# Moving the retention loop's key decay, its copy and the norm's scaling from VectorE to ScalarE, and the norm weight into the gate

## The chip, the cores and the metric

The kernel runs on all 8 cores of one Trainium2 chip. Each core takes one of the 8 sequences (2048 tokens of 1024 features) and computes the whole layer for it; the cores exchange nothing. The metric is the device time of the slowest core, in microseconds (us). Three runs of the kernel before gave 3813.51, 3819.28 and 3826.0 us; the median is 3819.28 us.

## The reference

One transformer layer: a modulated layer norm, gated linear attention with 4 heads (256 key and 512 value channels each), then a second modulated norm and a mixture of 8 experts of which 2 count for each token. What matters for this change is the attention's end and its recurrence:

```python
S_new = jnp.exp(blast)[:, :, 0, :, None] * S + jnp.einsum('bhtd,bhte->bhde', kdec, vi)
o = o * jax.lax.rsqrt(jnp.mean(o * o, axis=-1, keepdims=True) + EPS) * rms_w
gate = jax.nn.silu(x @ Wg.T)
return o.reshape(B, N, DV) * gate @ Wout.T
```

`rms_w` has 512 values, one for each value channel of a head, and is the same for all heads. So the product `o_norm * rms_w * gate` can be formed in any order.

## The kernel before, in words

The attention part works on four slabs of 512 tokens (`for s in range(NSLAB)`). In each slab come, in this order: the layer norm; the log decays; the q and k projections; the value projection and the gate projection; the chunk loop; the output projection. After all slabs the expert part runs (L782 and L803 are its two matmuls), and the change doesn't touch it.

**The two projections** (L537 to L563) form the values into `vslab` and the gate into `gslab`. Each has 8 weight chunks, and each chunk 4 tiles of 128 tokens by 256 channels, so 32 tiles per slab: eight matmuls (L547) sum one tile in one of four PSUM banks. VectorE evicts a value tile (L554); ScalarE evicts a gate tile and applies Silu (L560).

**The chunk loop** goes over 4 blocks of 128 tokens and, inside, over the 4 heads: 16 turns per slab, 64 in all. One turn, in the order in which it is written:

- TensorE: queries times the old state (L577), queries times keys (L583); VectorE masks the result (L588); TensorE multiplies it with the values (L591). The output of the turn is now in PSUM bank `p4`.
- For the two halves of the keys: a decay by the factor of the chunk's end (L597, VectorE, into `kdecf_sb`) and a transpose (L601, TensorE). Both halves are known to the dependency tracker as one buffer, so the second decay waits for the first transpose. VectorE copies the transposed keys from PSUM to `kdect_sb` (L605).
- TensorE multiplies keys and values (L608, two matmuls); VectorE updates the two halves of the state (L616 in the first block, L620 later); ScalarE copies the state as bf16 into `S_bf` (L624).
- The norm: ScalarE squares `p4` (L627), VectorE sums along the row (L629), ScalarE takes the root (L631), VectorE the reciprocal (L634); VectorE multiplies `p4` by it and by `rmswbc`, the broadcast `rms_w` (L636), and then by the gate (L640).
- TensorE transposes the gated output (L649) and VectorE copies it to `ogbuf` (L653). These stand at the start of the next turn, ahead of its L577.

Every engine works through its own instructions in the written order. A small class (`Sched`) records for every operation the buffers that it reads and writes, and makes it wait on semaphores for earlier operations on other engines, and on its own for VectorE and ScalarE. The buffers are tracked by name: `gslab` is one buffer as a whole, and a PSUM bank counts as written even by its readers.

Of the kernel before, what the change touches and what calls it, by code (L numbers as in the profile page):

```python
# [8 lines left out]
AF = mybir.ActivationFunctionType  # L9
ALU = mybir.AluOpType  # L10
AX = mybir.AxisListType
# [138 lines left out]
def build_program(core_b):  # L150
# [29 lines left out]
    with contextlib.ExitStack() as st:  # L180
# [13 lines left out]
        scratch = sb("scratch", [128, 512], F32)  # L194
# [6 lines left out]
        rmswbc = sb("rmswbc", [128, HV], BF16)  # L201
# [8 lines left out]
        redc = sb("redc", [128, 8], F32)  # L210
# [17 lines left out]
        p4 = ps("p4", [128, 512], F32)  # L228
        p5 = ps("p5", [128, 512], F32)
        pT = ps("pT", [128, 1024], BF16)  # L230
# [9 lines left out]
        def buf(nm):  # L240
            if nm not in B:
                B[nm] = Buf(nm)
            return B[nm]
# [8 lines left out]
        def V(fn, reads=(), writes=(), deps=()):  # L252
            return sch.op("vector", fn, reads, writes, deps)

        def C(fn, reads=(), writes=(), deps=()):
            return sch.op("scalar", fn, reads, writes, deps)
# [4 lines left out]
        def G(fn, reads=(), writes=(), deps=()):  # L261
# [11 lines left out]
            writes=[buf("xT")])  # L273
# [199 lines left out]
        for s in range(NSLAB):  # L473
# [66 lines left out]
            for half, wdram_, dstbuf, dstb, actf in (  # L540
                    (0, wvT_d, vslab, bv, None), (1, wgT_d, gslab, bgt, AF.Silu)):
                for nv in range(8):
                    wb, wbb = stream_wvg_chunk(wdram_, nv, 8, 256)
                    for t4 in range(4):
                        pbk, pbf = vg_pool[(nv * 4 + t4) % 4]
                        for k in range(8):
                            T(lambda e, k=k, t4=t4, wb=wb, pbk=pbk: e.matmul(  # L547
                                pbk[:, 0:256],
                                hbuf[:, k * 512 + t4 * 128: k * 512 + t4 * 128 + 128],
                                wb[:, k * 256:(k + 1) * 256],  # L550
                                start=(k == 0), stop=(k == 7)),
                                reads=[wbb, bh], writes=[pbf])
                        if actf is None:
                            V(lambda e, nv=nv, t4=t4, pbk=pbk, dstbuf=dstbuf: e.tensor_copy(  # L554
                                out=dstbuf[:, t4 * 2048 + nv * 256: t4 * 2048 + (nv + 1) * 256],
                                in_=pbk[:, 0:256]),
                                reads=[pbf], writes=[dstb])
                        else:
                            C(lambda e, nv=nv, t4=t4, pbk=pbk, dstbuf=dstbuf, actf=actf:
                              e.activation(  # L560
                                  out=dstbuf[:, t4 * 2048 + nv * 256: t4 * 2048 + (nv + 1) * 256],
                                  in_=pbk[:, 0:256], func=actf),
                                reads=[pbf], writes=[dstb])  # L563
            wvg_pool[0] = [wvg[:, 0:2048], wvg[:, 2048:4096]]
            bwvg_pool[0] = [bwvg[0], bwvg[1]]
            pend_tr = []
            for t4 in range(4):
# [3 lines left out]
                for h in range(NH):  # L571
# [22 lines left out]
                        reads=[batm, bv], writes=[pb["p4"]])  # L594
                    for j in (0, 1):
                        T_eb = eblastT[:, (2 * h + j) * 16 + tau: (2 * h + j) * 16 + tau + 1]
                        V(lambda e, j=j, qcols=qcols, T_eb=T_eb: e.tensor_single_scalar(  # L597
                            out=kdecf_sb[:, j * 128:(j + 1) * 128],
                            in_=kd_sb[:, qcols[j]:qcols[j] + 128], scalar=T_eb, op=ALU.mult),
                            reads=[bk[2 * h + j], beb], writes=[bkdecf])  # L600
                        T(lambda e, j=j: e.transpose(  # L601
                            pT[:, j * 128:(j + 1) * 128], kdecf_sb[:, j * 128:(j + 1) * 128],
                            identb),
                            reads=[bkdecf, buf("consb")], writes=[pb["pT"]])
                    V(lambda e: e.tensor_copy(out=kdect_sb[:, :], in_=pT[:, 0:256]),  # L605
                      reads=[pb["pT"]], writes=[bkdect])
                    for j, pbk, pbf in ((0, p2, pb["p2"]), (1, p3, pb["p3"])):
                        T(lambda e, j=j, h=h, pbk=pbk, vt=vt: e.matmul(  # L608
# [3 lines left out]
                    for j, pbk, pbf in ((0, p2, pb["p2"]), (1, p3, pb["p3"])):  # L612
# [11 lines left out]
                    C(lambda e, h=h: e.copy(out=S_bf[:, h * 1024:(h + 1) * 1024],  # L624
                                            in_=S[:, h * 1024:(h + 1) * 1024]),
                      reads=[bS[h]], writes=[bSbf[h]])
                    C(lambda e: e.activation(out=scratch[:, :], in_=p4[:, :], func=AF.Square),  # L627
                      reads=[pb["p4"]], writes=[bscr])
                    V(lambda e: e.reduce_sum(out=redc[:, 0:1], in_=scratch[:, :], axis=AX.X),  # L629
                      reads=[bscr], writes=[bredc])  # L630
                    C(lambda e: e.activation(out=redc[:, 1:2], in_=redc[:, 0:1], func=AF.Sqrt,  # L631
                                             scale=cfl[:, 4:5], bias=cfl[:, 0:1]),
                      reads=[bredc, buf("cfl")], writes=[bredc])
                    V(lambda e: e.reciprocal(out=redc[:, 2:3], in_=redc[:, 1:2]),  # L634
                      reads=[bredc], writes=[bredc])
                    V(lambda e: e.scalar_tensor_tensor(  # L636
                        out=scratch[:, :], in0=p4[:, :], scalar=redc[:, 2:3],
                        in1=rmswbc[:, :], op0=ALU.mult, op1=ALU.mult),
                        reads=[pb["p4"], bredc, buf("rmswbc")], writes=[bscr])
                    V(lambda e, h=h, gt=gt: e.tensor_tensor(  # L640
                        out=gt[:, h * 512:(h + 1) * 512], in0=scratch[:, :],
                        in1=gt[:, h * 512:(h + 1) * 512], op=ALU.mult),
# [272 lines left out]
```

How the kernel before makes its waits and increments, by code:

```python
                    def body(eng, ename=ename, ops=ops):  # L132
                        waited = {}
                        for i, (fn, dd, wkey) in enumerate(ops):
                            for e2, _k2 in sorted(dd):
                                tgt = opsem[e2][dd[(e2, _k2)]]
                                assert tgt is not None, (ename, i, e2, _k2)
                                k, v = tgt
                                if waited.get(k, 0) < v:
                                    eng.wait_ge(sems[k], v)
                                    waited[k] = v
                            inst = fn(eng)
                            mysem = opsem[ename][i]
                            if mysem is not None:
                                inst.then_inc(sems[mysem[0]], incof[ename])
```

## Time and profile before

| | |
|---|---|
| median of three runs | 3819.28 us |
| the profiled execution's own time | 3816.79 us |
| its span on the slowest core (core 1) | 3815.2 us |
| TensorE, VectorE, ScalarE busy, of the span | 70%, 27%, 18% |
| median spans of the two dies | 3802.4 and 3801.2 us |

The profile is one execution, on the slowest core. An engine's busy share is a mean over stages that differ; what a change does inside the chunk loop is read from the loop's own stretch and from the order of time in one turn. A row of the timeline has start, duration, engine, line, operation, output and inputs, and in brackets how long the engine was idle before and what released it.

### The profile page before, as it was taken

The page shows a single profiled execution, that of the slowest core. Times are in us where ns is not written, and L with a number is a line of the kernel's source. Part 1 is how long each engine was busy: PE and PEld are TensorE (multiplying, and loading weights), DVE is VectorE, ACT ScalarE, POOL GpSimd, SP SyncE. Part 2 cuts the span into 40 slices and gives each one's busy share as a digit, 9 for nine tenths or more (in the row PEclk, how much of TensorE's full clock was granted, in tenths as well). Part 3 has the DMA queues.
Part 4 walks back from the last instruction along what each step waited for, and adds up shares of the span by engine and source line. Part 5 has one row for each costly group of instructions (what it writes and reads, how often), then busy time and mean ns, then how long its engine had stood idle before and what let it go on. Part 6 is the DMA issues. An engine that isn't in the chain of part 4 may idle for free.

```text
span 3815.2 us, 36972 instructions; the slowest of 8 cores (3791.6 to 3815.2 us)
## 1 busy us (share of the span) xinstructions
PE 2676.7 (70%) x12923; PEld 1253.3 (33%) x12923; DVE 1038.6 (27%) x1961; ACT 686.3 (18%) x1136; POOL 266.5 (7%) x463
## 2 busy tenths in 40 slices
PE   1563367335733584354999999999739999999997
PEld 0251125112511152111444444444314444444443
DVE  0314431443234323443211221122341122112121
ACT  0311131112111212122122111221121221112210
POOL 0110011001100010000000000000000000000000
PEclk9885588557855786576999999999859999999998
DMA  9460045103610261020444444444204344443445
GB/s 207 69 92 4 3 63 93 19 0 49 109 20 0 45 108 25 0 42 12 77 67 72 77 67 72 72 71 79 45 6 80 62 75 67 71 81 64 72 72 138
DMA packets 84361, 233.48 MB, mean 61 GB/s; under 512 B 7851, under 2 KB 8236, under 8 KB 82006
## 3 DMA queue, kind: packets, MB, share of 16 engines
q0 software_dynamic: 82400, 214.09, 34.2%
q1 hardware_dynamic: 1782, 17.03, 1.2%
q8 instruction: 109, 1.79, 0.2%
q14 instruction: 70, 0.57, 0.0%
HBM read 436.76 MB, written 8.39 MB: 117 GB/s over the span
## 4 chain that ended last, share of the span: by engine, by line
PE 64%; DVE 14%; DMA 9%; issue 7%; ACT 4%; DVEq 1%; ACTq 0%; POOL 0%; POOLq 0%
PE p L782 22%; PE p L803 22%; PE p L547 7%; PE p L667 3%; DMA bigbuf<-wmod 3%; DVE S L620 2%; PE p L467 2%; DMA wvg<-w2t 2%; DMA vslab<-w1t 1%; PE p L577 1%; DVE scratch L636 1%; DMA ogbuf<-WvTt 1%; DMA ogbuf<-WgTt 1%; DVE gslab L640 1%; DVE redc L629 1%
## 5 line engine op out<-in xcount | busy, mean ns | idle before, releaser
L803 PE MATMUL p<-bigbuf,wvg 128*128 128x512 bf16 x4096 | 897.9, 381 | 46.6 <-DVE bigbuf L793 35.5
L782 PE MATMUL p<-hbuf,vslab 128*128 128x512 bf16 x4096 | 902.4, 383 | 13.7 <-DMA vslab<-w1t 7.8
L803 PEld LDWEIGHTS p<-bigbuf,wvg 128*128 128x128 bf16 x4096 | 401.5, 98 | 543.0 <-issue 75.1
L782 PEld LDWEIGHTS p<-hbuf,vslab 128*128 128x128 bf16 x4096 | 402.3, 99 | 510.1 <-issue 43.8
L789 ACT ACTIVATE bigbuf<-p 128x512 bf16<-128x512 f32 x512 | 305.7, 597 | 1458.8 <-PE p L782 1420.0
L812 DVE SCALAR_TENSOR_TENSOR xTsb<-p,modc,xTsb 128x512 f32<-128x512 f32 x256 | 180.4, 746 | 752.8 <-PE p L803 752.8
L793 DVE TENSOR_TENSOR bigbuf<-bigbuf,vslab 128x1024 bf16<-128x1024 bf16 x256 | 177.2, 692 | 756.4 <-ACT bigbuf L789 756.4
L649 PE MATMUL pU<-consb,gslab 128*128 128x128 bf16 x256 | 37.5, 300 | 406.3 <-DVE gslab L640 406.3
L547 PE MATMUL p<-ogbuf,hbuf 128*128 128x256 bf16 x1024 | 148.7, 316 | 108.7 <-DMA ogbuf<-WvTt 55.0
L649 PEld LDWEIGHTS pU<-consb,gslab 128*128 128x128 bf16 x256 | 22.2, 126 | 460.0 <-issue 460.0
L772 POOL DMA_DIRECT2D vslab<-w1t x128 | 90.3, 708 | 1074.0 <-PE p L782 1038.5
L624 ACT CAST S_bf<-S 128x1024 bf16<-128x1024 f32 x64 | 66.8, 1044 | 539.9 <-DVE S L620 512.3
L547 PEld LDWEIGHTS p<-ogbuf,hbuf 128*128 128x128 bf16 x1024 | 114.3, 113 | 140.7 <-issue 113.2
L402 POOL DMA_DIRECT2D wvg<-w2t x128 | 68.3, 536 | 876.0 <-PE p L803 840.5
L547 PE MATMUL p<-wvg,hbuf 128*128 128x256 bf16 x1024 | 114.4, 272 | 3.6 <-DMA wvg<-WvTt 3.4
L667 PE MATMUL p<-ogbuf,hbuf 128*128 128x512 bf16 x408 | 97.8, 392 | 25.4 <-DVE xTsb L672 23.4
L547 PEld LDWEIGHTS p<-wvg,hbuf 128*128 128x128 bf16 x1024 | 100.0, 98 | 16.9 <-issue 5.4
L620 DVE SCALAR_TENSOR_TENSOR S<-S,eblastT,p 128x512 f32<-128x512 f32 x120 | 89.6, 746 | 56.3 <-PE p L608 50.0
L415 ACT ACTIVATE vslab<-xTsb 128x512 bf16<-128x512 f32 x64 | 37.6, 622 | 339.4 <-PE p L422 191.3
L467 PE MATMUL p<-hbuf 128*128 128x512 bf16 x408 | 96.2, 391 | 0.2 <-DMA hbuf<-WqTt 0.2
L554 DVE CAST vslab<-p 128x256 bf16<-128x256 f32 x128 | 54.3, 424 | 133.2 <-PE p L547 132.9
L608 PE MATMUL p<-vslab,bigbuf 128*128 128x512 bf16 x128 | 63.0, 593 | 34.8 <-DVE bigbuf L605 34.8
(129 smaller groups left out, 1548.3 us busy)
## 6 DMA issues: line engine op xcount, KB each, us to landing
vslab<-w1t POOLq DMA_DIRECT2D x128, 512.0 KB, 5.4
wvg<-w2t POOLq DMA_DIRECT2D x128, 512.0 KB, 5.5
hbuf<-WoutTt POOLq DMA_DIRECT2D x51, 256.0 KB, 4.8
bigbuf<-wmod POOLq DMA_DIRECT2D x8, 1536.0 KB, 16.5
wvg<-WvTt POOLq DMA_DIRECT2D x16, 512.0 KB, 9.4
ogbuf<-WvTt POOLq DMA_DIRECT2D x16, 512.0 KB, 6.2
wvg<-WgTt POOLq DMA_DIRECT2D x16, 512.0 KB, 9.4
ogbuf<-WgTt POOLq DMA_DIRECT2D x16, 512.0 KB, 5.4
```

Source lines behind the costliest of these rows:

```text
L402: G(lambda e: e.dma_start(out=dst[:, :].rearrange("p (kt m) -> p kt m", kt=kt), in_=dram4[ci]), writes=[bb])
L467: T(lambda e, k=k, wb=wb, pbank=pbank: e.matmul(pbank[:, :], wb[:, k * 128:(k + 1) * 128], hbuf[:, k * 512:(k + 1) * 512], start=(k == 0), ...
L547: T(lambda e, k=k, t4=t4, wb=wb, pbk=pbk: e.matmul(pbk[:, 0:256], hbuf[:, k * 512 + t4 * 128: k * 512 + t4 * 128 + 128], wb[:, k * 256:(k ...
L620: V(lambda e, scol=scol, pbk=pbk, T_eb=T_eb: e.scalar_tensor_tensor(out=S[:, scol:scol + 512], in0=S[:, scol:scol + 512], scalar=T_eb, in1 ...
L624: C(lambda e, h=h: e.copy(out=S_bf[:, h * 1024:(h + 1) * 1024], in_=S[:, h * 1024:(h + 1) * 1024]), reads=[bS[h]], writes=[bSbf[h]])
L667: T(lambda e, kk=kk, k=k, wb=wb: e.matmul(p0[:, :], wb[:, k * 128:(k + 1) * 128], ogbuf[:, kk * 512:(kk + 1) * 512], start=(kk == 0), stop ...
L772: G(lambda e, e_i=e_i, m2=m2, wb=wb: e.dma_start(out=wb.rearrange("p (mm kt m) -> p mm kt m", mm=2, kt=8), in_=w1_d[e_i * 16 + m2 * 2: e_i ...
L782: T(lambda e, k=k, n2=n2, mi=mi, wb=wb, pbk=pbk: e.matmul(pbk[:, :], wb[:, mi * 1024 + k * 128: mi * 1024 + (k + 1) * 128], hbuf[:, k * 10 ...
L789: C(lambda e, m=m, n2=n2, pbk=pbk: e.activation(out=bigbuf[:, m * 1024 + n2 * 512: m * 1024 + (n2 + 1) * 512], in_=pbk[:, :], func=AF.Gelu ...
L793: V(lambda e, m=m: e.tensor_tensor(out=bigbuf[:, m * 1024: (m + 1) * 1024], in0=bigbuf[:, m * 1024: (m + 1) * 1024], in1=gate_bc[:, 0:1024 ...
L803: T(lambda e, k=k, n2=n2, wb=wb, pbk=pbk: e.matmul(pbk[:, :], wb[:, k * 128:(k + 1) * 128], bigbuf[:, k * 1024 + n2 * 512: k * 1024 + n2 * ...
L812: V(lambda e, md=md, tc0=tc0, pbk=pbk, sx=sx: e.scalar_tensor_tensor(out=xT[:, md * N + tc0: md * N + tc0 + 512], in0=pbk[:, :], scalar=mo ...
```

## The change

Four things are done in the loop, and one in the gate projection.

1. The decay of the keys (L597) and the copy of the transposed keys (L605) go from VectorE to ScalarE.
2. The sum of squares is the accumulator output of the Square itself; the VectorE reduction (L629) goes.
3. The scaling by the reciprocal (L636) goes to ScalarE, as an Identity with the reciprocal as its per-row scale. It doesn't multiply by `rms_w` any more.
4. Instead, a new VectorE multiplication by `rms_w`, in place, follows each gate tile's Silu. There are 32 of them per slab, 128 in all.

```diff
+                            V(lambda e, nv=nv, t4=t4, dstbuf=dstbuf: e.tensor_tensor(
+                                out=dstbuf[:, t4 * 2048 + nv * 256: t4 * 2048 + (nv + 1) * 256],
+                                in0=dstbuf[:, t4 * 2048 + nv * 256: t4 * 2048 + (nv + 1) * 256],
+                                in1=rmswbc[:, (nv % 2) * 256: (nv % 2) * 256 + 256],
+                                op=ALU.mult),
+                                reads=[dstb, buf("rmswbc")], writes=[dstb])
...
-                        V(lambda e, j=j, qcols=qcols, T_eb=T_eb: e.tensor_single_scalar(
+                        C(lambda e, j=j, qcols=qcols, T_eb=T_eb: e.mul(
                             out=kdecf_sb[:, j * 128:(j + 1) * 128],
-                            in_=kd_sb[:, qcols[j]:qcols[j] + 128], scalar=T_eb, op=ALU.mult),
+                            in_=kd_sb[:, qcols[j]:qcols[j] + 128], mul=T_eb),
...
-                    V(lambda e: e.tensor_copy(out=kdect_sb[:, :], in_=pT[:, 0:256]),
+                    C(lambda e: e.copy(out=kdect_sb[:, :], in_=pT[:, 0:256]),
...
-                    C(lambda e: e.activation(out=scratch[:, :], in_=p4[:, :], func=AF.Square),
-                      reads=[pb["p4"]], writes=[bscr])
-                    V(lambda e: e.reduce_sum(out=redc[:, 0:1], in_=scratch[:, :], axis=AX.X),
-                      reads=[bscr], writes=[bredc])
+                    C(lambda e: e.activation(out=scratch[:, :], in_=p4[:, :], func=AF.Square,
+                                             accum_out=redc[:, 0:1]),
+                      reads=[pb["p4"]], writes=[bscr, bredc])
...
-                    V(lambda e: e.scalar_tensor_tensor(
-                        out=scratch[:, :], in0=p4[:, :], scalar=redc[:, 2:3],
-                        in1=rmswbc[:, :], op0=ALU.mult, op1=ALU.mult),
-                        reads=[pb["p4"], bredc, buf("rmswbc")], writes=[bscr])
+                    C(lambda e: e.activation(out=scratch[:, :], in_=p4[:, :], func=AF.Identity,
+                                             scale=redc[:, 2:3]),
+                      reads=[pb["p4"], bredc], writes=[bscr])
```

The order of ScalarE's instructions before, from the end of the q and k projections of the third slab to the end of the first turn of its chunk loop (L560 is the Silu, L624 to L631 the turn; the bracket names the engines whose semaphores the instruction waits on, "scalar" being its own):

```order
L510 ACTIVATE bigbuf<-p,cfl 128x512 [waits sem_tensor,sem_vector]
L513 ACTIVATE bigbuf<-p,cfl 128x512 [waits sem_scalar,sem_vector]
L560 ACTIVATE gslab<-p 128x256 [waits sem_tensor]
L560 ACTIVATE gslab<-p 128x256 [waits sem_scalar,sem_tensor] x31
L624 CAST S_bf<-S 128x1024 [waits sem_tensor,sem_vector]
L627 ACTIVATE scratch<-p 128x512 [waits sem_tensor]
L631 ACTIVATE redc<-redc,cfl 128x1 [waits sem_vector]
```

The same stretch of ScalarE now (every line number past the new multiplication is higher: L603 is the decay, L611 the copy, L633 the Square, L641 the Identity):

```order
L510 ACTIVATE bigbuf<-p,cfl 128x512 [waits sem_tensor,sem_vector]
L513 ACTIVATE bigbuf<-p,cfl 128x512 [waits sem_scalar,sem_vector]
L560 ACTIVATE gslab<-p 128x256 [waits sem_tensor]
L560 ACTIVATE gslab<-p 128x256 [waits sem_tensor,sem_vector] x31
L603 ACTIVATE bigbuf<-bigbuf,eblastT 128x128
L603 ACTIVATE bigbuf<-bigbuf,eblastT 128x128 [waits sem_scalar,sem_tensor]
L611 COPY bigbuf<-pT 128x256 [waits sem_tensor]
L630 CAST S_bf<-S 128x1024 [waits sem_vector]
L633 ACTIVATE scratch,redc<-p 128x512
L636 ACTIVATE redc<-redc,cfl 128x1 [waits sem_scalar]
L641 ACTIVATE scratch<-p,redc 128x512 [waits sem_vector]
```

Three instructions of a turn have become seven. The root waits for ScalarE itself and no longer for VectorE, and from the second gate tile on each Silu waits for VectorE.

VectorE before, one turn of the loop's later blocks (L588 is the mask, L653 the copy to `ogbuf`):

```order
L588 TENSOR_TENSOR bigbuf<-p,consb 128x128 [waits sem_tensor]
L597 TENSOR_SCALAR bigbuf<-bigbuf,eblastT 128x128
L597 TENSOR_SCALAR bigbuf<-bigbuf,eblastT 128x128 [waits sem_tensor,sem_vector]
L605 COPY bigbuf<-pT 128x256 [waits sem_tensor]
L620 SCALAR_TENSOR_TENSOR S<-S,eblastT,p 128x512 [waits sem_tensor]
L620 SCALAR_TENSOR_TENSOR S<-S,eblastT,p 128x512 [waits sem_tensor,sem_vector]
L629 TENSOR_REDUCE redc<-scratch 128x1 [waits sem_scalar]
L634 RECIPROCAL redc<-redc 128x1 [waits sem_scalar]
L636 SCALAR_TENSOR_TENSOR scratch<-p,redc,rmswbc 128x512 [waits sem_vector]
L640 TENSOR_TENSOR gslab<-scratch,gslab 128x512 [waits sem_vector]
```

VectorE now, from the evictions of the value projection of the first slab to the gating in its first turn (L564 is the new multiplication, L594 the mask, L622 the first block's state):

```order
L554 CAST vslab<-p 128x256 [waits sem_tensor]
L554 CAST vslab<-p 128x256 [waits sem_tensor,sem_vector] x31
L564 TENSOR_TENSOR gslab<-gslab,rmswbc 128x256 [waits sem_scalar] x32
L594 TENSOR_TENSOR bigbuf<-p,consb 128x128 [waits sem_consb,sem_tensor]
L622 COPY S<-p 128x512 [waits sem_tensor]
L622 COPY S<-p 128x512 [waits sem_tensor,sem_vector]
L639 RECIPROCAL redc<-redc 128x1 [waits sem_scalar]
L644 TENSOR_TENSOR gslab<-scratch,gslab 128x512 [waits sem_scalar]
```

In a turn VectorE keeps the mask, the two state updates, the reciprocal, the gating and the copy to `ogbuf`. The 32 multiplications stand ahead of the first turn's mask. TensorE's order is unchanged.

## Rows read from the trace of the kernel before

**Rows 1.** The page: its span, and the chain that ended last, by engine.
```profile
span 3815.2 us, 36972 instructions; the slowest of 8 cores (3791.6 to 3815.2 us)
PE 64%; DVE 14%; DMA 9%; issue 7%; ACT 4%; DVEq 1%; ACTq 0%; POOL 0%; POOLq 0%
```
**Rows 2.** Second slab's chunk loop: PE, PEld, DVE, ACT, POOL busy; clock, DMA, GB/s.
```profile
680.00:862.00 182.00, 54.88 (x199) 19.91 (x199) 81.79 (x172) 33.17 (x51) 0.00 (x0) 0.50 0.00 0
```
**Rows 3.** One turn of the chunk loop in order of time.
```profile
710.71 0.59 PE L649 MATMUL pU<-consb,gslab 128*128 128x128 bf16 x4 [6.24 <-DVE gslab L640]
...
712.68 0.24 DVE L597 TENSOR_SCALAR bigbuf<-bigbuf,eblastT 128x128 bf16<-128x128 bf16 x1
...
712.91 0.59 PE L591 MATMUL p<-vslab,bigbuf 128*128 128x512 bf16 x1 [0.55 <-DVE bigbuf L588]
...
713.28 0.31 PE L601 MATMUL pT<-consb,bigbuf 128*128 128x128 bf16 x1
713.78 0.26 DVE L597 TENSOR_SCALAR bigbuf<-bigbuf,eblastT 128x128 bf16<-128x128 bf16 x1 [0.86 <-PE pT L601]
...
714.18 0.27 PE L601 MATMUL pT<-consb,bigbuf 128*128 128x128 bf16 x1 [0.58 <-DVE bigbuf L597]
714.55 0.29 DVE L605 COPY bigbuf<-pT 128x256 bf16<-128x256 bf16 x1 [0.52 <-PE pT L601]
...
714.99 1.01 PE L608 MATMUL p<-vslab,bigbuf 128*128 128x512 bf16 x2 [0.54 <-DVE bigbuf L605]
...
717.37 1.04 ACT L624 CAST S_bf<-S 128x1024 bf16<-128x1024 f32 x1 [8.72 <-DVE S L620]
718.32 0.59 ACT L627 ACTIVATE scratch<-p 128x512 f32<-128x512 f32 x1
719.01 0.69 DVE L629 TENSOR_REDUCE redc<-scratch 128x1 f32<-128x512 f32 x1 [1.73 <-ACT scratch L627]
719.79 0.39 ACT L631 ACTIVATE redc<-redc,cfl 128x1 f32<-128x1 f32 x1 [0.88 <-DVE redc L629]
720.28 0.17 DVE L634 RECIPROCAL redc<-redc 128x1 f32<-128x1 f32 x1 [0.58 <-ACT redc L631]
720.55 0.75 DVE L636 SCALAR_TENSOR_TENSOR scratch<-p,redc,rmswbc 128x512 f32<-128x512 f32 x1
721.40 0.69 DVE L640 TENSOR_TENSOR gslab<-scratch,gslab 128x512 bf16<-128x512 f32 x1
...
722.24 0.59 PE L649 MATMUL pU<-consb,gslab 128*128 128x128 bf16 x4 [6.24 <-DVE gslab L640]
```
**Rows 4.** Groups by line and shape: count, busy us, mean ns; idle before, releasers.
```profile
L793 DVE TENSOR_TENSOR bigbuf<-bigbuf,vslab 128x1024 bf16<-128x1024 bf16 x256 | 177.2, 692 | 756.4 <-ACT bigbuf L789 756.4
...
L560 ACT ACTIVATE gslab<-p 128x256 bf16<-128x256 f32 x128 | 49.2, 384 | 126.6 <-PE p L547 124.8
...
L415 ACT ACTIVATE vslab<-xTsb 128x512 bf16<-128x512 f32 x64 | 37.6, 622 | 339.4 <-PE p L422 191.3 <-DVE modc L328 104.8 <-DVE xTsb L672 42.2
...
L513 ACT ACTIVATE bigbuf<-p,cfl 128x512 bf16<-128x512 f32 x32 | 22.0, 687 | 4.3
...
L734 ACT ACTIVATE gsc<-gsc 128x1 f32<-128x1 f32 x16 | 3.2, 203 | 19.9 <-DVE gsc L731 19.9
```
**Rows 5.** Second slab's gate projection, one run of TensorE between two waits for weights.
```profile
648.23 6.41 PE L547 MATMUL p<-ogbuf,hbuf 128*128 128x256 bf16 x32 [6.61 <-DMA ogbuf<-WgTt]
654.47 7.15 PE L547 MATMUL p<-wvg,hbuf 128*128 128x256 bf16 x64
661.46 3.66 PE L547 MATMUL p<-ogbuf,hbuf 128*128 128x256 bf16 x32
```
**Rows 6.** The same run on ScalarE: one gate tile's Silu at full rate.
```profile
660.85 0.38 ACT L560 ACTIVATE gslab<-p 128x256 bf16<-128x256 f32 x1 [0.49 <-PE p L547]
```
**Rows 7.** First slab: the last Silu and the first mask of the chunk loop.
```profile
287.18 0.38 ACT L560 ACTIVATE gslab<-p 128x256 bf16<-128x256 f32 x1 [0.49 <-PE p L547]
287.30 0.29 DVE L588 TENSOR_TENSOR bigbuf<-p,consb 128x128 bf16<-128x128 f32 x1 [47.19 <-PE p L583]
```

## The prediction, made before the changed kernel ran

> **What bounds the kernel now.** I read the page first. The chain that ended last belongs to TensorE for 64% and to VectorE for only 14% [rows 1]. Most of the 64% is the expert part, which the change leaves alone. So I went on to the stretch that the diff touches. In the second slab's chunk loop TensorE is busy 54.88 of 182 us, VectorE 81.79, ScalarE 33.17, and no data is moved; TensorE's granted clock is 0.50, its lower level [rows 2]. No engine is full. That is the picture of a chain of short steps that hand over to each other, and such a chain is priced step by step, not by an engine's busy sum.
>
> The timeline of one turn shows the chain [rows 3]. From one set of output transposes (L649) to the next it is 722.24 - 710.71 = 11.53 us. There are 64 turns, so the loop is worth 64 x 11.53 = 738 us, a little less in the first block of the first slab. The reader should follow who ends last at each hand-over: first TensorE with L591; then transpose, decay, transpose, copy; keys times values; the state update; on ScalarE the cast L624 and right behind it the Square L627; then the norm, VectorE and ScalarE in turn, down to the gating L640, for which TensorE waited 6.24 us. A microsecond saved or added on this chain is a microsecond of the turn.
>
> **The change, part by part, in one turn.** Durations come from the profiled execution, whose own time is 3816.79 us; the sum is made against that. The median of the three runs is 2.5 us higher.
>
> *First decay.* Before, it runs at 712.68 for 0.24 us, while TensorE is busy with L591 from 712.91; the first transpose stands behind L591 and starts at 713.28 [rows 3]. So the decay was hidden. Now it stands behind the Identity of the turn before on ScalarE, which ends before the gating starts, over 2 us earlier than its transpose can start. Worth nothing either way; the cover is L591 and the output transposes. If that cover were gone it would cost a ScalarE pass, 0.40 us below.
>
> *Second decay.* It waits for the first transpose and the second transpose waits for it, so it is on the chain: 0.26 us on VectorE [rows 3]. On ScalarE I build it from rows. A 128x256 eviction takes 384 ns [rows 4] and a 128x512 Square 0.59 us [rows 3]: 0.81 ns for each further element, so 128 elements from PSUM would be 0.28 us. The same kind of pass from SBUF is 622 ns, 0.03 more; one with a per-row operand is 687 ns, 0.09 to 0.10 more [rows 4]. Together 0.40 us: **+0.15** with rounding. The bounds are 0.28 (if neither addition holds) and 0.40: +0.02 to +0.15. I take the upper end, because the operand is per row and the data lies in SBUF.
>
> *Copy of the transposed keys.* 0.29 us on VectorE [rows 3] against 384 ns for the same size on ScalarE [rows 4]: **+0.09**. The handoffs from TensorE to ScalarE and back I take as equal to those with VectorE. Two pairs of them change engine; 0.05 us for each of the two, either way, is my estimate of the uncertainty, half of the 0.1 us that each handoff of the norm chain shows [rows 3]: -0.10 to +0.10.
>
> A rule of the Trainium skill speaks against these two moves. "ScalarE: Activation LUTs", in its rules for kernel authors, tells to put multiplications on VectorE, since that engine is up to about three times as fast per element in bf16. The rows agree in sign: by them the two moves cost 0.24 us a turn, 15 us over 64 turns. The same page (what a table load costs) gives 186 ns plus 0.833 ns per element, and 93 ns for each per-row operand, which is my estimate of 386 ns for the decay and 399 ns for the copy; the sum below would change by less than 0.02 us a turn.
>
> *The sum of squares.* From the start of the Square to the start of the root it is 719.79 - 718.32 = 1.47 us: Square 0.59, handover, reduction 0.69, handover [rows 3]. What remains is Square, a handover of 0.10 (ScalarE waits for its own result), and whatever it costs to hand out the accumulator. No row shows that. From below it is nothing: 0.69 us in all, a gain of 0.78. From above I take the reduction itself, 0.69: then the gain is 0.09. The nearest row is the smallest ScalarE instruction of the kernel, one value per row, 203 ns [rows 4]; the other candidate is the root with two per-row operands, 0.39 [rows 3]. I take 0.20: 0.59 + 0.20 + 0.10 = 0.89, a gain of **-0.58**.
>
> *The scaling.* Start to start, L636 to L640, it is 721.40 - 720.55 = 0.85 us [rows 3]. The Identity reads the same bank with one per-row operand, which is the 687 ns form [rows 4], and hands over in 0.10: 0.78, **-0.07**. From reciprocal to scaling there was a wait of VectorE on itself (720.45 to 720.55); now it is a handover to ScalarE, which the turn shows at 0.09 (reduction end 719.70, root 719.79) [rows 3]. No change.
>
> What does not move: the cast L624 still stands ahead of the Square, the state update still ends last before it, and the gating is still what the output transposes wait for. VectorE loses work on this chain but was idle there.
>
> Sum of a turn: +0.15 + 0.09 - 0.58 - 0.07 = -0.41 us; 64 turns: **-26 us**.
>
> *The gate projection.* After the change each Silu waits for the multiplication of the tile before, because `gslab` is tracked as one buffer: Silu, handover, multiplication, handover become a loop of their own. The multiplication is not in the trace. A bf16 product of 1024 elements takes 692 ns [rows 4] and the product of 128 elements 0.29 us, though from PSUM [rows 7]. A tile of 256 elements takes no less than a quarter of 692 ns, 0.17 us, and no more than the whole, 0.69; I take the second row's 0.29, since it has a small tile's fixed part in it. Loop: 0.384 + 0.10 + 0.29 + 0.09 = 0.87 us. TensorE needs 0.38 + 0.49 = 0.87 us for a tile at its best [rows 6]. These are equal, so I expect no loss in the run: the four PSUM banks let TensorE be up to three tiles ahead, and after at most 16 tiles (128 matmuls) it waits more than 6 us for weights anyway [rows 5].
>
> What does show is the end. Behind the last Silu (287.18 + 0.38) stands the last multiplication, at about 287.66 to 287.95, and on VectorE ahead of the first mask, which ran at 287.30 [rows 7]. The mask moves by 0.65 to 0.7 us, once per slab: **+2.7 us** over four slabs, bounds 0 and, with a multiplication of 0.69, 4.4. All else that is queued behind it on VectorE waits for later results.
>
> Total: -26.2 + 2.7 = -23.5, so 3816.8 - 23.5 = **3793 us**. The end points: all steps at their good bounds give per turn +0.02 + 0.09 - 0.10 - 0.78 - 0.07 = -0.84, or -54 us; all at their bad bounds +0.15 + 0.09 + 0.10 - 0.09 - 0.07 = +0.18, or +12 us, and 4 more at the slab ends: +16. A multiplication of 0.69 us would make the loop of the gate projection 1.27 us and add 24 us, as the third rival works it out: +40. So 3763 to 3857 is possible if everything conspires.
>
> **The rivals.**
>
> *The accumulator is dear.* If handing it out costs 0.5 us instead of 0.20, the turn gains only 0.11 us, 7 us in all; with the slab ends -4: 3812 us, which can't be told from no change. For it: no row has this operation, and it must wait for the whole row to be summed. Against it: one value per row takes 203 ns otherwise [rows 4].
>
> *The handoffs favour ScalarE.* If the accumulator is free and the handovers between TensorE and ScalarE are 0.05 us shorter each way, the turn is -0.71 and the whole -45 + 3 = -42: 3774 us. For it: the second decay waits on VectorE for TensorE and then for VectorE itself, which may be two steps; against it: the decay then waits for two as well.
>
> *The gate projection becomes a lock-step, and the kernel slower.* If Silu, multiplication and their two waits take R us per tile instead of 0.87, TensorE is held back as soon as its lead of three tiles is used up. A slab has runs of 12 and 16 tiles between waits for weights (and one of 4, within the banks). The loss is 28 x (R - 0.87) - 2 x 2.6 us per slab. The gain of the loop, 26 us, is eaten at 6.5 us per slab, that is R = 1.29; from there on it decides. At R = 1.45 the loss is 11.0 us per slab, 44 in all, and the time 3816.8 - 26 + 44 = 3835 us. For it: the loop and the tile time are equal on paper, so any error goes straight to TensorE. Against it: it takes 0.4 us of error on four terms, of which only the multiplication lacks a row of its own size, and that one at its upper bound stops just short.
>
> **How the numbers follow.** The forecast, a gain between 12 and 38 us, gets 0.70; the dear accumulator (a gain below 11.5 us) 0.14; the favourable handoffs (over 38 us) 0.11; the lock-step 0.05. About 0.3%, 11.5 us, is what a measurement of this kernel can tell from no change. Faster: 0.70 + 0.11 = 0.81; the dear accumulator is mostly the same, 0.13, and one part of it slower; with the lock-step, slower is 0.06. The range for 8 in 10 leaves out most of the lock-step and the ends of the two others: 3777 to 3809 us. It takes in that the median stands 2.5 us over the profiled execution.
>
> **What would show it.** In the changed profile a turn should last 11.1 us. Right: the decay about 0.40 and the copy 0.38 us on ScalarE; root 0.9 us after the Square's start; Identity 0.68 us; the gating 0.1 us behind it; TensorE's wait for the gating down from 6.24 us. The 128 multiplications should be about 0.29 us each, with Silu starts still 0.87 us apart in a full run, and the first mask of a slab 0.65 us later than before against the last Silu. The forecast is wrong if the root follows the Square by more than 1.3 us, if the second transpose starts more than 0.3 us later against the first than the 0.90 us of before, or if TensorE waits for PSUM banks in the gate projection.

## The result, and the profile after

The changed kernel took 3787.03 us (median of ten runs) against 3819.36 us; the ratio is 0.9909, with a 95% interval from 0.9896 to 0.9922. In a second series it took 3782.37 us beside 3824.64 us, a ratio of 0.9883 (0.985 to 0.9917). So it is faster by about 1%, 35 to 45 us, where 24 were forecast with 3793 us. Some executions of most kernels here run with a lower granted clock on one die or both (0.757 to 0.772 on one die of the run of 4098.03 us, 0.841 to 0.845 on the other) and take longer; the ratios, and the two times given for the kernel with the norm before the cast, leave them out, which is why a median can stand higher than its ratio says.

The page's first line and its chain, by engine:

```profile
span 3799.0 us, 36786 instructions; the slowest of 8 cores (3752.3 to 3799.0 us)
PE 64%; DVE 10%; DMA 10%; ACT 8%; issue 6%; DVEq 0%; ACTq 0%; POOL 0%; POOLq 0%
```

VectorE has gone from 14% to 10% of the chain and ScalarE from 4% to 8% [rows 1]. The work on the chain has changed engine; that alone says nothing about its length. 160 us of the second slab's chunk loop, with the columns of [rows 2]:

```profile
675.00:835.00 160.00, 53.20 (x190) 19.18 (x191) 45.12 (x88) 54.48 (x116) 0.00 (x0) 0.50 0.00 0
```

No engine is full here either, and the granted clock is the same 0.50. VectorE's busy share fell from 45% [rows 2] to 28%, ScalarE's rose from 18% to 34%. One turn, in order of time (the start, the duration; the counterpart of [rows 3]):

```profile
718.11 0.58 PE L653 MATMUL pU<-consb,gslab 128*128 128x128 bf16 x4 [5.46 <-DVE gslab L644]
...
720.30 0.58 PE L597 MATMUL p<-vslab,bigbuf 128*128 128x512 bf16 x1 [0.54 <-DVE bigbuf L594]
720.68 0.31 PE L607 MATMUL pT<-consb,bigbuf 128*128 128x128 bf16 x1
721.09 0.40 ACT L603 ACTIVATE bigbuf<-bigbuf,eblastT 128x128 bf16<-128x128 bf16 x1 [3.63 <-PE pT L607]
721.64 0.26 PE L607 MATMUL pT<-consb,bigbuf 128*128 128x128 bf16 x1 [0.64 <-ACT bigbuf L603]
721.99 0.37 ACT L611 COPY bigbuf<-pT 128x256 bf16<-128x256 bf16 x1 [0.50 <-PE pT L607]
722.51 1.01 PE L614 MATMUL p<-vslab,bigbuf 128*128 128x512 bf16 x2 [0.61 <-ACT bigbuf L611]
723.20 1.60 DVE L626 SCALAR_TENSOR_TENSOR S<-S,eblastT,p 128x512 f32<-128x512 f32 x2 [3.04 <-PE p L614]
724.89 1.04 ACT L630 CAST S_bf<-S 128x1024 bf16<-128x1024 f32 x1 [2.52 <-DVE S L626]
725.84 0.59 ACT L633 ACTIVATE scratch<-p 128x512 f32<-128x512 f32 x1
726.33 0.19 ACT L633 ACTIVATION_READ_ACCUMULATOR scratch<-p 128x1 f32 x1
726.61 0.39 ACT L636 ACTIVATE redc<-redc,cfl 128x1 f32<-128x1 f32 x1
727.10 0.17 DVE L639 RECIPROCAL redc<-redc 128x1 f32<-128x1 f32 x1 [2.30 <-ACT redc L636]
727.36 0.69 ACT L641 ACTIVATE scratch<-p,redc 128x512 f32<-128x512 f32 x1 [0.36 <-DVE redc L639]
727.94 0.39 ACT L603 ACTIVATE bigbuf<-bigbuf,eblastT 128x128 bf16<-128x128 bf16 x1
728.15 0.69 DVE L644 TENSOR_TENSOR gslab<-scratch,gslab 128x512 bf16<-128x512 f32 x1 [0.88 <-ACT scratch L641]
728.99 0.58 PE L653 MATMUL pU<-consb,gslab 128*128 128x128 bf16 x4 [5.47 <-DVE gslab L644]
...
731.56 0.31 PE L607 MATMUL pT<-consb,bigbuf 128*128 128x128 bf16 x1
```

The turn is 728.99 - 718.11 = 10.88 us, 0.65 less than the 11.53 of before [rows 3]. To read where it went, subtract starts, pair by pair:

| from, to | before | after | difference | forecast |
|---|---|---|---|---|
| first transpose, keys times values | 1.71 | 1.83 | +0.12 | +0.24 |
| Square, root | 1.47 | 0.77 | -0.70 | -0.58 |
| scaling, gating | 0.85 | 0.79 | -0.06 | -0.07 |
| the rest of the turn | 7.50 | 7.49 | 0 | 0 |

Three further groups, line by line and by shape (count, busy us, mean ns; idle before):

```profile
L603 ACT ACTIVATE bigbuf<-bigbuf,eblastT 128x128 bf16<-128x128 bf16 x128 | 50.7, 396 | 220.2 <-PE pT L607 220.2
...
L564 DVE TENSOR_TENSOR gslab<-gslab,rmswbc 128x256 bf16<-128x256 bf16 x128 | 37.4, 292 | 148.0 <-ACT gslab L560 148.0
...
L633 ACT ACTIVATION_READ_ACCUMULATOR scratch<-p 128x1 f32 x64 | 12.3, 192 | 0.0
```

The accumulator is handed out by an instruction of its own, 192 ns long.

In the gate projection of the second slab, the answer to [rows 6] is a Silu and the multiplication that follows it:

```profile
640.77 0.38 ACT L560 ACTIVATE gslab<-p 128x256 bf16<-128x256 f32 x1 [0.49 <-DVE gslab L564]
641.64 0.38 ACT L560 ACTIVATE gslab<-p 128x256 bf16<-128x256 f32 x1 [0.49 <-DVE gslab L564]
...
641.26 0.29 DVE L564 TENSOR_TENSOR gslab<-gslab,rmswbc 128x256 bf16<-128x256 bf16 x1 [0.58 <-ACT gslab L560]
```

The Silus are still 0.87 us apart, but the name in the bracket is new: the multiplication, not TensorE, now ends last before them. The two loops are so close that the profile changes its releaser without a change in the period. And the end of the first slab's gate projection, for [rows 7]:

```profile
288.12 0.38 ACT L560 ACTIVATE gslab<-p 128x256 bf16<-128x256 f32 x1 [0.51 <-PE p L589]
...
288.61 0.29 DVE L564 TENSOR_TENSOR gslab<-gslab,rmswbc 128x256 bf16<-128x256 bf16 x1 [0.60 <-ACT gslab L560]
288.82 0.28 DVE L594 TENSOR_TENSOR bigbuf<-p,consb 128x128 bf16<-128x128 f32 x1
```

The mask starts 0.70 us after the last Silu, 0.12 before [rows 7]: 0.58 us later.

### The profile page after: what moved, and what is told of

Same layout as the page of the kernel before. It is cut to its first block, busy times and chain, and to the rows that moved or that the text cites. A ratio compares the mean times of both kernels' runs of the same rounds, so it can differ in the third digit from the quotient of the medians.

```text
span 3799.0 us, 36786 instructions; the slowest of 8 cores (3752.3 to 3799.0 us)
## 1 busy us (share of the span) xinstructions
PE 2689.5 (71%) x12713; PEld 1261.1 (33%) x12923; DVE 938.0 (25%) x1769; ACT 803.2 (21%) x1456; POOL 266.5 (7%) x463
## 4 chain that ended last, share of the span: by engine, by line
PE 64%; DVE 10%; DMA 10%; ACT 8%; issue 6%; DVEq 0%; ACTq 0%; POOL 0%; POOLq 0%
PE p L786 22%; PE p L807 22%; PE p L547 7%; PE p L671 3%; DMA bigbuf<-wmod 3%; DVE S L626 2%; PE p L467 2%; DMA vslab<-w1t 2%; ACT S_bf L630 2%; DMA wvg<-w2t 2%; DMA ogbuf<-WvTt 1%; DMA ogbuf<-WgTt 1%; PE p L583 1%; DVE gslab L644 1%; ACT scratch L641 1%
## 5 line engine op out<-in xcount | busy, mean ns | idle before, releaser
L786 PE MATMUL p<-hbuf,vslab 128*128 128x512 bf16 x4012 | 911.8, 387 | 18.0 <-DMA vslab<-w1t 9.1
L653 PE MATMUL pU<-consb,gslab 128*128 128x128 bf16 x256 | 37.4, 300 | 356.3 <-DVE gslab L644 356.3
L776 POOL DMA_DIRECT2D vslab<-w1t x128 | 90.3, 708 | 1089.8 <-PE p L786 1035.2
L653 PEld LDWEIGHTS pU<-consb,gslab 128*128 128x128 bf16 x256 | 22.2, 126 | 410.6 <-issue 410.6
L626 DVE SCALAR_TENSOR_TENSOR S<-S,eblastT,p 128x512 f32<-128x512 f32 x120 | 89.6, 747 | 188.1 <-PE p L614 175.4
L603 ACT ACTIVATE bigbuf<-bigbuf,eblastT 128x128 bf16<-128x128 bf16 x128 | 50.7, 396 | 220.2 <-PE pT L607 220.2
```

Of the source, the lines that this page charges most:

```text
L626: V(lambda e, scol=scol, pbk=pbk, T_eb=T_eb: e.scalar_tensor_tensor(out=S[:, scol:scol + 512], in0=S[:, scol:scol + 512], scalar=T_eb, in1 ...
L776: G(lambda e, e_i=e_i, m2=m2, wb=wb: e.dma_start(out=wb.rearrange("p (mm kt m) -> p mm kt m", mm=2, kt=8), in_=w1_d[e_i * 16 + m2 * 2: e_i ...
L786: T(lambda e, k=k, n2=n2, mi=mi, wb=wb, pbk=pbk: e.matmul(pbk[:, :], wb[:, mi * 1024 + k * 128: mi * 1024 + (k + 1) * 128], hbuf[:, k * 10 ...
```

## The experiments

Eight further kernels ran beside the kernel before, one of them the changed kernel again. The time of the whole scatters by more than some of the effects, so I also took from each trace the four chunk loops (from the first L583, queries times keys, to the output projection's first matmul) and the value and gate projections of slabs 2 to 4 (the first slab's scatter too much: 88.7 to 103.9 us on the eight cores of the changed kernel). The loops repeat closely: on the eight cores of one execution the four loops of the kernel before add up to 740.1 to 741.5 us, those of the changed one to 698.6 to 699.9. On core 1:

| kernel | ratio to before (95%) | four chunk loops, us | against before | gate and value projection, slabs 2 to 4, us |
|---|---|---|---|---|
| before | 1 | 740.2 | | 93.3, 90.5, 89.7 |
| whole change | 0.9909 (0.9896 to 0.9922) | 698.7 | -41.5 | 92.9, 90.0, 90.9 |
| whole change again | 0.9883 (0.985 to 0.9917) | 698.9 | -41.3 | 90.0, 91.9, 90.3 |
| accumulator only | 0.9894 (0.9857 to 0.9931) | 696.9 | -43.3 | 92.3, 89.9, 89.8 |
| decays and copy only | 1.0027 (1.0 to 1.0054) | 747.8 | +7.6 | 91.5, 90.2, 90.5 |
| scaling and folded weight only | 1.0002 (0.9973 to 1.0032) | 735.9 | -4.3 | 91.8, 90.0, 91.8 |
| all but decays and copy | 0.988 (0.9844 to 0.9916) | 691.2 | -49.0 | 90.1, 90.0, 90.1 |
| gate loop stretched | 1.0023 (0.9999 to 1.0048) | 711.1 | -29.1 | 100.6, 100.0, 100.7 |
| norm before the cast | two runs: 3577.0, 3588.7 us | 490.6 | -249.6 | 89.9, 90.3, 89.5 |
| norm first, decays apart | 0.9214 (0.9166 to 0.9262) | 438.8 | -301.4 | 91.4, 90.1, 89.6 |

**One part alone: the accumulator.**

```diff
-                    C(lambda e: e.activation(out=scratch[:, :], in_=p4[:, :], func=AF.Square),
-                      reads=[pb["p4"]], writes=[bscr])
-                    V(lambda e: e.reduce_sum(out=redc[:, 0:1], in_=scratch[:, :], axis=AX.X),
-                      reads=[bscr], writes=[bredc])
+                    C(lambda e: e.activation(out=scratch[:, :], in_=p4[:, :], func=AF.Square,
+                                             accum_out=redc[:, 0:1]),
+                      reads=[pb["p4"]], writes=[bscr, bredc])
```

> The kernel before, with the sum of squares as the Square's accumulator output and nothing else; decays, copy and scaling stay on VectorE. Theory (a chain of hand-overs; in the changed profile the root starts 0.77 us after the Square, 1.47 before): -0.70 us a turn, 64 turns, -45 us, so about 3774 us, faster than the whole change. Rival (VectorE is what had to be relieved, the moves are the gain): only the reduction's 0.69 us of VectorE goes, the other steps keep their waits, less than half of the whole gain, 3800 us or more.

It took 3782.79 us, and its loops are 43.3 us shorter, more than the whole change's 41.5. In the whole time the two can't be told apart (0.9894 against 0.9909 and 0.9883), so that it is faster than the whole change is shown in the loops alone, by 1.8 us. From its timeline, one turn's norm:

```profile
717.23 0.59 ACT L627 ACTIVATE scratch<-p 128x512 f32<-128x512 f32 x1
717.72 0.19 ACT L627 ACTIVATION_READ_ACCUMULATOR scratch<-p 128x1 f32 x1
718.00 0.39 ACT L630 ACTIVATE redc<-redc,cfl 128x1 f32<-128x1 f32 x1
718.49 0.16 DVE L633 RECIPROCAL redc<-redc 128x1 f32<-128x1 f32 x1 [2.30 <-ACT redc L630]
```

Again 0.77 us from Square to root. This one edit carries the gain. The rival, that relieving VectorE is what helps, would have left less than half of it here.

**One part alone: decays and copy on ScalarE.**

```diff
-                        V(lambda e, j=j, qcols=qcols, T_eb=T_eb: e.tensor_single_scalar(
+                        C(lambda e, j=j, qcols=qcols, T_eb=T_eb: e.mul(
...
-                    V(lambda e: e.tensor_copy(out=kdect_sb[:, :], in_=pT[:, 0:256]),
+                    C(lambda e: e.copy(out=kdect_sb[:, :], in_=pT[:, 0:256]),
```

> The kernel before, with only the two decays and the copy of the transposed keys on ScalarE. Theory: first transpose to keys times values 1.83 us (1.71 before), +0.12 us a turn, +8 us, about 3827 us, which is within what can be told from no change. Rival (relief of VectorE): faster, by up to 20 us.

The ratio is 1.0027, which is 10 us, with an interval that reaches down to no change; the loops are 7.6 us longer, as the theory has it (8). It is not faster, so the rival, the relief of VectorE, is refuted a second time.

```profile
717.49 0.31 PE L601 MATMUL pT<-consb,bigbuf 128*128 128x128 bf16 x1
717.90 0.40 ACT L597 ACTIVATE bigbuf<-bigbuf,eblastT 128x128 bf16<-128x128 bf16 x1 [5.11 <-PE pT L601]
718.45 0.27 PE L601 MATMUL pT<-consb,bigbuf 128*128 128x128 bf16 x1 [0.64 <-ACT bigbuf L597]
718.80 0.37 ACT L605 COPY bigbuf<-pT 128x256 bf16<-128x256 bf16 x1 [0.50 <-PE pT L601]
719.32 1.01 PE L608 MATMUL p<-vslab,bigbuf 128*128 128x512 bf16 x2 [0.61 <-ACT bigbuf L605]
```

From the first transpose to keys times values: 719.32 - 717.49 = 1.83 us, as in the whole change.

**One part alone: scaling on ScalarE, weight folded into the gate.** Its edit is the first and the last hunk of the diff shown with the change.

> The kernel before, with only the scaling on ScalarE and the norm weight multiplied into the gate. Theory: scaling to gating 0.79 instead of 0.85 us, -0.06 us a turn, -4 us, and +1 us at the slab ends; 3816 us, no change. Rival (the gate projection gives back what is missing: the loop of the changed profile is 41.6 us shorter and the whole only 34.8): +3 us or more, with a longer gate projection in the profile, 92 us or more per slab instead of 90.

1.0002: no change in the whole. The loops are 4.3 us shorter, and the projections of slabs 2 to 4 take 91.8, 90.0 and 91.8 us, which is within the 89.4 to 93.3 of the kernel before's eight cores. The rival's longer gate projection isn't there.

**The whole change without the decays and the copy.** The second experiment's edit, undone in the changed kernel.

> The changed kernel with the two decays and the copy back on VectorE: accumulator, scaling on ScalarE, folded weight. Theory: -0.76 us a turn and about +1 us at the slab ends, -48 us, 3771 us, 8 us faster than... the whole change's 0.65 us a turn allow for 0.11 us. Rival (relief of VectorE): slower than the changed kernel, 3790 us or more.

3780.39 us, a ratio of 0.988; the loops are 49.0 us shorter, 7.5 better than with the whole change. So the parts add up: -43.3 - 4.3 = -47.6 without decays and copy (49.0 measured), and with +7.6 for them -40.0 (41.5 measured). What the two moves cost is shown in the loops; in the whole time it is too small to be told.

**The whole change again.** The changed kernel, unaltered.

> The changed kernel unaltered, timed again beside the one-part kernels' successors. Theory: the chunk loops take 698.7 us instead of 740.2 and nothing else moves, so -41 us within what the other stages scatter, a ratio of about 0.989. Rival (something outside the loop gives back 7 us): a ratio of 0.991 or more and a stage outside the loop that is longer on most cores.

0.9883, which is 44.7 us of 3824.64, against 41 in the loops. So the second series lacks nothing of what the loops give, and nothing in the change explains the 7 us that seemed to be missing in the first; I take them for scatter, though the first series' interval, 30 to 40 us, just leaves out the 41.5 of its loops. Outside the loops the traces don't decide it: core by core the expert part of this run is between 13.6 us shorter and 11.1 us longer than in the kernel before. It scatters in the first profiled execution too: its expert part took between 2011.7 and 2050.9 us on the eight cores, in that of before between 2012.5 and 2028.3, and the change does not touch it.

**The gate loop stretched.** Each tile's multiplication is cut into four that wait for each other.

```diff
+                            for q in range(4):
-                            V(lambda e, nv=nv, t4=t4, dstbuf=dstbuf: e.tensor_tensor(
+                                V(lambda e, nv=nv, t4=t4, dstbuf=dstbuf, q=q: e.tensor_tensor(
-                                out=dstbuf[:, t4 * 2048 + nv * 256: t4 * 2048 + (nv + 1) * 256],
+                                    out=dstbuf[:, t4 * 2048 + nv * 256 + q * 64: t4 * 2048 + nv * 256 + (q + 1) * 64],
...
```

> The changed kernel with each gate tile's multiplication cut into four of 64 columns, each waiting for the one before: the loop of Silu and multiplication becomes 0.384 + 0.10 + 4 x 0.2 + 3 x 0.1 + 0.09 = 1.67 us instead of 0.87, the chunk loop is untouched. Lock-step rule of the prediction: 28 x (1.67 - 0.87) - 2 x 2.6 = 17 us per slab, 69 us in all, about 3855 us, slower than the kernel before. Rival (the waits for weights absorb it, as they absorbed the loop of 0.87): less than 10 us in all.

3833.59 us, 51 us more than the changed kernel in the same series (3782.37), and not to be told from the kernel before, where slower was expected. Here the lock-step exists, and this is how it looks (second slab):

```profile
640.47 0.38 ACT L560 ACTIVATE gslab<-p 128x256 bf16<-128x256 f32 x1 [1.27 <-DVE gslab L565]
640.96 1.08 DVE L565 TENSOR_TENSOR gslab<-gslab,rmswbc 128x64 bf16<-128x64 bf16 x4 [0.58 <-ACT gslab L560]
641.00 1.03 PE L547 MATMUL p<-wvg,hbuf 128*128 128x256 bf16 x8 [0.36 <-ACT gslab L560]
642.13 0.39 ACT L560 ACTIVATE gslab<-p 128x256 bf16<-128x256 f32 x1 [1.27 <-DVE gslab L565]
642.62 1.08 DVE L565 TENSOR_TENSOR gslab<-gslab,rmswbc 128x64 bf16<-128x64 bf16 x4 [0.58 <-ACT gslab L560]
642.66 1.03 PE L547 MATMUL p<-wvg,hbuf 128*128 128x256 bf16 x8 [0.63 <-ACT gslab L560]
```

Silus are 1.66 us apart, and TensorE stands before a tile for up to 0.63 us until ScalarE frees a bank. The loop's length came out as worked out (1.67); its price was over-estimated: 51 us instead of 69. About 10 us per slab stand in the projections (100.6 instead of 91) and 3 us at the head of the chunk loop, where the first mask waits for the last multiplications (711.1 instead of 698.9 over four). The rule had counted every tile of a run at TensorE's full rate and three tiles of lead. In the trace the first tiles after a wait for weights are themselves slow (the 32 matmuls from 657.96 on, four tiles, take 5.37 us, where four tiles at full rate take 3.5), and four banks let TensorE finish a run four tiles ahead (the run before ends with the matmuls at 650.95, 1.03 us long, and four Silus start behind them, from 652.08 to 657.06).

**The norm ahead of the cast.** In the changed kernel ScalarE gets Square, root and scaling before the cast of the state, and VectorE the reciprocal between the two state updates. The order of the calls in a turn:

```diff
+ Square with accumulator (ScalarE); root (ScalarE)
  state update, first half (VectorE)
+ reciprocal (VectorE)
  state update, second half (VectorE)
+ scaling (ScalarE)
  cast of the state (ScalarE)
- Square with accumulator; root; reciprocal; scaling
  gating (VectorE)
```

> The changed kernel with the norm put ahead of the state on ScalarE: Square, root and scaling stand in front of the cast of the state, the reciprocal between the two state updates. Theory (a chain of hand-overs in which the Square only waits for its place in ScalarE's queue): the gating ends about 3.2 us after the keys-times-values matmuls start instead of 6.3, a turn of 7.7 instead of 10.88 us, 64 x 3.1 = 200 us less, about 3587 us. Rival (the state is the chain: update, cast and the next turn's use of it): the cast ends no earlier than before against the update, so the turn shortens by less than 1 us, 3720 us or more.

It took 3577.0 and 3588.7 us in two runs (forecast 3587), too few for a ratio; the loops are 208 us shorter than with the whole change (forecast 200). A turn is 715.09 - 707.46 = 7.63 us (7.7). From its timeline:

```profile
707.46 0.58 PE L654 MATMUL pU<-consb,gslab 128*128 128x128 bf16 x4 [2.22 <-DVE gslab L645]
...
710.03 0.31 PE L607 MATMUL pT<-consb,bigbuf 128*128 128x128 bf16 x1
...
711.34 0.37 ACT L611 COPY bigbuf<-pT 128x256 bf16<-128x256 bf16 x1 [0.50 <-PE pT L607]
711.61 0.60 ACT L618 ACTIVATE scratch<-p 128x512 f32<-128x512 f32 x1
711.86 1.01 PE L614 MATMUL p<-vslab,bigbuf 128*128 128x512 bf16 x2 [0.61 <-ACT bigbuf L611]
...
714.23 1.04 ACT L642 CAST S_bf<-S 128x1024 bf16<-128x1024 f32 x1
714.25 0.69 DVE L645 TENSOR_TENSOR gslab<-scratch,gslab 128x512 bf16<-128x512 f32 x1
715.09 0.58 PE L654 MATMUL pU<-consb,gslab 128*128 128x128 bf16 x4 [2.22 <-DVE gslab L645]
```

The Square starts 0.25 us before keys times values, where it started 3.33 us behind them (722.51 to 725.84 above), and TensorE waits 2.22 us for the gating instead of 5.47. The rival, that the state's way through the cast sets the turn, is refuted: the cast now runs beside the gating, and no instruction of the trace waits for it. A head's state is used one block later, that is four turns on.

**And the decays apart.**

```diff
-        bkdecf = buf("kdecf")
+        bkdecf = [buf("kdecf0"), buf("kdecf1")]
...
-                            reads=[bk[2 * h + j], beb], writes=[bkdecf])
+                            reads=[bk[2 * h + j], beb], writes=[bkdecf[j]])
```

> As the kernel with the norm ahead of the cast, and the two key halves tracked as two buffers, so that the second decay doesn't wait for the first transpose. Theory: the second transpose follows the first at once instead of 0.96 us later, about 0.65 us a turn, 64 turns, 42 us less than the kernel with the norm ahead alone, about 3545 us. Rival (the decays then wait in ScalarE's queue behind the cast and come late): no less than that kernel.

3527.49 us (3545 expected), a ratio of 0.9214 (0.9166 to 0.9262): 7.9% less than the kernel before, and less than the kernel with the norm ahead alone (3577.0 and 3588.7). A turn is 712.71 - 705.87 = 6.84 us, 0.79 less than without the split, where 0.65 was expected. Both transposes now stand in one row, and the copy follows:

```profile
705.87 0.59 PE L654 MATMUL pU<-consb,gslab 128*128 128x128 bf16 x4 [2.22 <-DVE gslab L645]
...
708.45 0.42 PE L607 MATMUL pT<-consb,bigbuf 128*128 128x128 bf16 x2
708.96 0.37 ACT L611 COPY bigbuf<-pT 128x256 bf16<-128x256 bf16 x1 [2.30 <-PE pT L607]
...
712.71 0.59 PE L654 MATMUL pU<-consb,gslab 128*128 128x128 bf16 x4 [2.22 <-DVE gslab L645]
```

From the first transpose to the copy: 0.51 us, 1.31 in the kernel with the norm ahead (710.03 to 711.34).

## Why the prediction was right, and where its sizes were off

The mechanism held: a chain of hand-overs, priced pair by pair. Direction, place and the order of the terms were right, and the single parts measured on their own add up to the whole. The size was short: -41.5 us in the loops, forecast as -26.2 in the turns and +2.7 at the slab ends. Three terms were off, all to the same side: the hand-over of the second decay and the copy (8 us), the accumulator (8 us) and the slab ends (1.7 us). No miss hides another. But the forecast was a gain of 12 to 38 us: the first series' 34.8 lies in it, while the second's 44.7 and the loops' 41.5 lie beyond it, where the prediction had put the favourable handoffs with a chance of 0.11. That the first series stayed inside is luck.

- **First decay, nothing.** Right: it starts at 727.94, right behind the Identity, 3.6 us ahead of its transpose at 731.56.
- **Second decay and copy, +0.24.** Half of that, +0.12. The durations were right (0.396 for 0.40, 0.37 for 0.384). The term that was mis-sized is the hand-over, which I took as equal on both engines. From transpose to decay it is 721.09 - 720.68 = 0.41 us on ScalarE and was 713.78 - 713.28 = 0.50 on VectorE [rows 3]. The copy's went the same way by less (0.35 and 0.37). The way back is 0.01 us longer for the decay (0.55 - 0.40 = 0.15 on ScalarE, 0.40 - 0.26 = 0.14 before), so equal. The trace shows where the first of these comes from. The second decay waits for two semaphores, its own engine's and TensorE's, and `Sched` issues the waits in the order of the engines' names: on VectorE its own stands behind TensorE's, on ScalarE ahead of it. The waits of each engine between the start of the transpose and that of the decay, in the kernel before and in the changed one:

```profile
L140 DVEq EVENT_SEMAPHORE  x2: 21/21/21, 713.6 to 713.7; - x2
...
L140 ACTq EVENT_SEMAPHORE  x1: 17/17/17, 721.0 to 721.0; - x1
```

On VectorE there are two, 0.07 us apart (713.64 and 713.71), though the second, for a decay that had ended at 712.92, had nothing left to wait for; on ScalarE there is one. That is 0.07 of the 0.09 us; the other 0.02 are what the copy's hand-over, with one wait on either engine, shows as well. No run with the waits in another order was made.

- **Sum of squares, -0.58.** It was -0.70. The hand-out takes 192 ns, for which I had taken 203. But it starts 0.49 us after the Square, while the Square's row is 0.59 long: it lies 0.10 us inside it. I had put it behind the end. Rows that I had show the same overlap: the Square before starts at 718.32, 0.09 us ahead of the end of the cast (717.37 + 1.04) [rows 3]. With that the term would have been about -0.67. It is 64 x 0.12 = 8 us, as much as the hand-over above.
- **Scaling, -0.07.** Measured -0.06; Identity 0.687 us long, as taken.
- **Gate projection, no loss in the run.** Right, with the multiplication at 292 ns (0.29 taken) and the Silus 0.87 us apart.
- **Slab ends, +2.7.** Too much. I read the first slab's end and multiplied by four. It moved by 0.58 us as read there. In the second slab the mask starts 0.70 us behind the last Silu (664.70 - 664.00) and stood 0.55 behind it before (677.11 - 676.56), because two more matmuls (L577) come first there: 0.15 us. Slabs 3 and 4 moved by the same, so the term is 0.58 + 3 x 0.15 = 1.0 us.

The rule of the Trainium skill that speaks against moving multiplications to ScalarE ("ScalarE: Activation LUTs", rules for kernel authors) names multiplications, so of the two moves it bears on the decay and not on the copy. For the decay its sign is borne out: from the first transpose to the second it is 0.96 us, 0.90 before [rows 3]. For the scaling, a multiplication of f32 values out of PSUM, the trace goes the other way: from its start to the gating it is 0.79 us on ScalarE and was 0.85 on VectorE, where it multiplied by `rms_w` as well. The formula on the same page of the Trainium skill (what a table load costs) gives 386 ns for the decay and 399 for the copy; the trace has 396 and 372, and the trace decides.

Of the rivals, the dear accumulator did not come: 0.18 us is what it adds to the Square, its handover included (0.77 - 0.59), where 0.30 was taken. The favourable handoffs came in their size, 0.09 + 0.02 - 0.01 = 0.10 us a turn, though nearly all of it at one place; the other half of that rival did not, for the accumulator is not free (0.77 us from Square to root, where it had 0.69). The turn, -0.65 us, lies nearer to this rival's -0.71 than to the forecast's -0.41. The lock-step did not come, but it is real: a loop longer by 0.8 us per tile costs 51 us.

## What to carry to other kernels

Price a chain of short steps by differences of starts in one turn of the trace, hand-overs included, and check each engine's queue for work that stands ahead of a step without needing to: here the norm stood behind the cast of the state, and putting it ahead gave 3.25 us a turn (10.88 to 7.63), five times what the whole change gave. A move to another engine is worth only what it takes out of the chain; two of these moves lengthened it, and a relieved engine that was idle there returned nothing. When two loops have the same length on paper, know the price of the next step over the edge before adding to either.

## What the runs showed of the hardware that was not expected

A Square with an accumulator output is two rows: the pass, 0.59 us, and an ACTIVATION_READ_ACCUMULATOR of 192 ns that begins 0.49 us after the pass began. The cast and the Square overlap in the same way, by 0.09 us, in both kernels. The root that reads the sum starts 0.77 us after the Square, where the same sum over VectorE's reduction took 1.47 us. The hand-over from TensorE to the decay was 0.41 us on ScalarE against 0.50 us on VectorE, for the same transpose and the same data, and 0.07 us of the difference is a second wait row on VectorE whose semaphore had long been raised.
